# A gated graph network on one core: the first graph's load in two halves, two adjacency chunks issued by ScalarE, eight warm products for eleven

**Trace summary.** How to read it: one execution, slowest core, us unless ns; L and a number is a source line. 1 busy time by engine, 2 the same in 40 slices (tenths; PEclk the granted TensorE clock), 3 DMA queues, 4 the chain that set the end, 5 groups by cost and what they waited for, 6 DMA issues and landing times.

```text
span 911.6 us, 15393 instructions
## 1 busy us (share of the span) xinstructions
PE 904.8 (99%) x4915; PEld 788.5 (86%) x4915; DVE 778.4 (85%) x1594; ACT 541.8 (59%) x1042; POOL 28.4 (3%) x40
## 2 busy tenths in 40 slices
PE   9999999999999999999999999999999999999997
PEld 7888888888888888888888888888888888888886
DVE  7988689887898888988889788898888888888887
ACT  5565566656665566656665566656665566556654
POOL 0000000000000000000000000000000000000001
PEclk9999999999999999999999999999999999999999
DMA  6222112322123221331213311133122421221213
GB/s 230 93 93 81 58 47 93 116 93 70 47 92 126 81 69 46 113 118 69 69 46 126 127 46 69 65 118 116 46 69 79 129 92 46 87 74 48 70 47 116
DMA packets 78251, 77.98 MB, mean 86 GB/s; under 512 B 8592, under 2 KB 56720, under 8 KB 78224
## 3 DMA queue, kind: packets, MB, share of 16 engines
q1 hardware_dynamic: 78224, 77.63, 25.5%
HBM read 44.57 MB, written 33.03 MB: 85 GB/s over the span
## 4 chain that ended last, share of the span: by engine, by line
PE 99%; DVE 0%; DVEq 0%; issue 0%
PE ps_r L487 14%; PE ps_v L393 9%; PE ps_v L394 9%; PE ps_v L395 9%; PE ps_r L394 9%; PE ps_r L393 9%; PE ps_r L395 9%; PE ps_agg L440 7%; PE ps_agg L447 7%; PE ps_agg L442 7%; PE ps_agg L399 1%; PE ps_x L447 1%; PE ps_x L442 1%; PE ps_x L440 1%; PE ps_r L499 1%; PE ps_v L618 1%
## 5 line engine op out<-in xcount | busy, mean ns | idle before, releaser
L736 ACT ACTIVATE z<-ps_r,bias 128x512 f32<-128x512 f32 x96 | 66.3, 690 | 148.0 <-PE ps_r L395 147.8
L393 PE MATMUL ps_r<-a_head,w_head 128*128 128x512 f32 x376 | 146.3, 389 | 0.0
L394 PE MATMUL ps_r<-a_rest,w_head 128*128 128x512 f32 x376 | 146.3, 389 | 0.0
L395 PE MATMUL ps_r<-a_head,w_rest 128*128 128x512 f32 x376 | 146.3, 389 | 0.0
L440 PE MATMUL ps_agg<-adj_head,hn_head 128*128 128x256 f32 x552 | 144.6, 284 | 0.0
L442 PE MATMUL ps_agg<-adj_rest,hn_head 128*128 128x256 f32 x552 | 143.0, 281 | 0.0
L447 PE MATMUL ps_agg<-adj_head,hn_rest 128*128 128x256 f32 x552 | 110.9, 283 | 0.0
L442 PEld LDWEIGHTS ps_agg<-adj_rest,hn_head 128*128 128x128 f32 x552 | 104.8, 190 | 1.8
L440 PEld LDWEIGHTS ps_agg<-adj_head,hn_head 128*128 128x128 f32 x552 | 104.0, 188 | 1.8
L685 ACT COPY rh<-ps_agg 128x256 f32<-128x256 f32 x184 | 68.8, 374 | 52.3 <-PE ps_agg L447 49.6
L787 ACT ACTIVATE r<-ps_r,bias 128x512 f32<-128x512 f32 x96 | 66.2, 690 | 40.1 <-PE ps_r L395 39.6
(11 more groups left out here) (142 smaller groups left out, 1944.3 us busy)
## 6 DMA issues: line engine op xcount, KB each, us to landing
bounce<-v SPq DMA_DIRECT2D x94, 256.0 KB, 2.0
hn<-bounce SPq DMA_DIRECT2D x256, 64.0 KB, 2.0
x_all<-in_x SPq DMA_DIRECT2D x16, 512.0 KB, 3.4
xt<-in_x_t SPq DMA_DIRECT2D x16, 512.0 KB, 4.3
hn_ended<-bounce SPq DMA_DIRECT2D x120, 64.0 KB, 2.0
out<-x_all SPq DMA_DIRECT2D x15, 512.0 KB, 2.7
x_all<-in_w_t SPq DMA_DIRECT2D x3, 512.0 KB, 7.1
x_all<-in_adj_t SPq DMA_DIRECT2D x4, 256.0 KB, 4.5
```

The lines of the kernel that those rows point to most:

```text
L393: nc.tensor.matmul(acc, lhs_head, rhs_head, start=first, stop=False, skip_group_check=joins)
L394: nc.tensor.matmul(acc, lhs_head, rhs_rest, start=False, stop=False, skip_group_check=joins)
L395: return nc.tensor.matmul(acc, lhs_rest, rhs_head, start=False, stop=last, skip_group_check=joins)
L736: nc.scalar.activation(z[:, o, :], ps_r[:, o, :], ACT.Sigmoid, bias=bias[:, 0, o:o + 1]).then_inc(z_ready, 1)
```

**Timings so far.**

| What | us |
|---|---|
| Median of 3 runs (lowest to highest) | 913.35 (912.86 to 913.41) |
| Profiled execution, its own time | 913.5 |
| Its span in the profile | 911.6 |
| TensorE matmul busy (share of the span) | 904.8 (99%) |
| VectorE busy | 778.4 (85%) |
| ScalarE busy | 541.8 (59%) |

**Task.**

```python
# x: (16, 512, 256) f32, adj: (512, 512) f32, three steps
h = x
for _ in range(3):
    a = einsum('nm,bmd->bnd', adj, h)            # a_in and a_out are the same here
    av = concatenate([a, a], axis=-1)
    z = sigmoid(lin(av, w3) + lin(h, u3))
    r = sigmoid(lin(av, w4) + lin(h, u3))
    hv = tanh(lin(av, w5) + lin(r * h, u5))
    h = (1 - z) * h + z * hv
return layernorm(x + h)
```

**Patch.** Graph 0's x is stored in DRAM as two contiguous halves (feature half k first), and loaded by two transfers of 256 KB, with the adjacency's chunk 0 between them and chunk 2 behind. ScalarE issues chunks 1 and 3, behind its table load. VectorE makes head and rest of half 0, the rest of chunk 0, and then head and rest of half 1. TensorE takes chunk 0 with half 0 (three products), then chunk 0 with half 1, and then chunks 1 to 3, each with half 0 before half 1. The loads of the other graphs' x now read two pieces of 2 KB for each partition. The warm products go from 11 to 8, and the tile that they read is set first.

```diff
-WARM_PRODUCTS = 11
+WARM_PRODUCTS = 8
...
+        first_half_landed = sem("first_half_landed")
...  (SyncE)
             def load_x(pair, parity):
-                sp.dma_start(x_all[:, bass.ds(2 * pair + parity, 1), :],
-                             x[bass.ds(2 * pair + parity, 1), :, :].rearrange("b p f -> p b f"),
+                sp.dma_start(x_all[:, bass.ds(2 * pair + parity, 1), :].rearrange("p b (k f) -> p (b k) f", k=K),
+                             x[bass.ds(2 * pair + parity, 1), :, :, :].rearrange("b k p f -> p (b k) f"),
                              ).then_inc(x_landed[parity], 16)
...
-            load_x(0, 0)
-            for c in range(C):
+            def load_adjacency(c):
                 sp.dma_start(adj_raw[:, c, :], adj_dram[:, c, :]).then_inc(adj_landed[c], 16)
+
+            def load_first_x(k, landed):
+                part = slice(k * (C * D // K), (k + 1) * (C * D // K))
+                sp.dma_start(x_all[:, 0, part], x[0, k, :, :]).then_inc(landed, 16)
+
+            load_first_x(0, first_half_landed)
+            load_adjacency(0)
+            load_first_x(1, x_landed[0])
+            load_adjacency(2)
...  (TensorE)
             def first_aggregation():
+                pe.wait_ge(hn_head_ready, 2)
+                pe.wait_ge(adj_head_ready, 1)
+                aggregate(0, 0, hn_head, adj_head, first=True)
+                pe.wait_ge(hn_rest_ready, 2)
+                aggregate(0, 0, hn_rest, adj_head)
+                pe.wait_ge(adj_rest_ready, 1)
+                aggregate(0, 0, hn_head, adj_rest)
+
                 pe.wait_ge(hn_head_ready, 4)
-                for c in range(C):
+                aggregate(1, 0, hn_head, adj_head, first=True)
+                aggregate(1, 0, hn_head, adj_rest)
+                pe.wait_ge(hn_rest_ready, 4)
+                aggregate(1, 0, hn_rest, adj_head)
+
+                for c in range(1, C):
                     pe.wait_ge(adj_head_ready, c + 1)
                     for k in range(K):
-                        aggregate(k, c, hn_head, adj_head, first=c == 0)
-                    if c == 0:
-                        pe.wait_ge(hn_rest_ready, 4)
-                    for k in range(K):
+                        aggregate(k, c, hn_head, adj_head)
                         aggregate(k, c, hn_rest, adj_head)
-                    pe.wait_ge(adj_rest_ready, c + 1)
-                    for k in range(K):
+                        if k == 0:
+                            pe.wait_ge(adj_rest_ready, c + 1)
                         last = aggregate(k, c, hn_head, adj_rest, last=c == C - 1)
...  (ScalarE, behind the table load)
+            for c in (1, 3):
+                act.dma_start(adj_raw[:, c, :], adj_dram[:, c, :]).then_inc(adj_landed[c], 16)
...  (VectorE)
+            nc.vector.memset(a_head[:, 0, :].bitcast(mybir.dt.uint32), 0).then_inc(warm_ready, 1)
             nc.vector.memset(zero[:, :], 0.0).then_inc(zero_ready, 1)
-            nc.vector.memset(a_head[:, 0, :].bitcast(mybir.dt.uint32), 0).then_inc(warm_ready, 1)
-            x_head(0, 0)
-            x_rest(0, 0)
-            for c in range(C):
+            dve.wait_ge(first_half_landed, 16)
+            first_x_head(0)
+            first_x_rest(0)
+            adjacency_rest(0)
+            dve.wait_ge(x_landed[0], 16)
+            first_x_head(1)
+            first_x_rest(1)
+            for c in range(1, C):
                 adjacency_rest(c)
```

More of the change, by code:

```diff
@@ L892, in x_head, with first_x_head, first_x_rest @@
                                             1.0, None, ALU.mult).then_inc(hn_head_ready, 2)
+            def first_x_head(k):
+                nc.vector.tensor_scalar(plain_nodes(hn_head, k), node_rows(rows(0, 0), k, slice(0, C)), 1.0, None, ALU.mult
+                                        ).then_inc(hn_head_ready, 2)
+            def first_x_rest(k):
+                dve.wait_ge(hn_head_ready, 2 * k + 2)
+                rest(plain_nodes(hn_rest, k), node_rows(rows(0, 0), k, slice(0, C)), plain_nodes(hn_head, k)
+                     ).then_inc(hn_rest_ready, 2)
             def x_rest(pair, parity):
@@ L1305 @@
     arrays = {
-        "x": np.ascontiguousarray(x.reshape(B, P, C, K, Q, E).transpose(0, 1, 4, 3, 2, 5).reshape(B, P, -1)),
+        "x": np.ascontiguousarray(x.reshape(B, P, C, K, Q, E).transpose(0, 1, 4, 3, 2, 5).reshape(B, P, K, -1)
+                                  .transpose(0, 2, 1, 3)),
         "x_t": np.ascontiguousarray(x.reshape(B, P, C, D).transpose(0, 3, 2, 1).reshape(B, D, N)),
```

**Predicted.** TensorE was taken to bound the kernel from its first microseconds. A start 1.35 us earlier, less 0.68 for three slow products, left 0.65: 913.35 - 0.65 = 912.7 us, range 911.8 to 913.7.

**After the run.** The edit hardly moved the run time (+0.24%).

| What | before | changed |
|---|---|---|
| Median of 15 runs each, us | 913.39 (912.86 to 913.86) | 914.89 (914.21 to 918.29) |
| Ratio to before | | 1.0024 (95%: 1.0017 to 1.0031) |
| Profiled execution: its own time, its span | 913.5, 911.6 | 915.87, 914.0 |
| PE / DVE / ACT busy | 904.8 / 778.4 / 541.8 | 905.4 / 778.2 / 541.9 |

The change made the kernel slower, by 1.50 us at the medians; 912.7 was forecast. The runs spread wider too: nine of the fifteen lie at 914.21 to 914.91, four at 916.88 to 918.29.

The account below looks back on a forecast made before the run.

Parts of the forecast that it names:

- the first real product: At the kernel's start, TensorE's first product after the warm ones: to move from 6.57 to about 5.2, by 1.35 us.
- about half of that gain: First aggregation: 1.35 us hold about three slow products, which cost 0.68 us later; the aggregation ends 0.65 us sooner.
- the second gate: Behind the first aggregation: its VectorE and ScalarE chain starts about 0.7 us earlier, so it passes the gain on.
- the wait of 0.28 us: At the second gate: read as waiting for VectorE and ScalarE work that begins with the first half's head.
- the sum: Whole kernel: 913.35 - 0.65 = 912.7 us, counting only the gain at the end of the first aggregation.
- the steady units: The kernel after its start: claimed untouched, so the change can be worth only what it moves at the start.
- the term of three slow products: First aggregation: if the pace doubles at the same moment as before, three slow products cost 3 x 0.227 = 0.68 us later.
- The way to the slower side: Start: pace doubles some 4 us later, nine products cost 0.23 us more each; 914.8, or 915.4 with waiting; slower chance 0.05.

**Why the prediction was wrong.**

**The main cause.** Most of the loss, 0.95 of 1.50 us, came because the VectorE stream grew by two instructions, from 848 to 850, and not from how fast anything is loaded. The two are waits that taking x by halves needs. They brought VectorE's next instruction fetch, one packet of 8 KB, into the last store of the output (it used to start behind the end of the execution). Three of the store's packets then started only when the fetch was through (912.51), and the time from the issue of the last stores to the end, the tail, went from 3.13 to 4.08 us. Two otherwise useless one-column memsets on VectorE, put into the kernel before, gave the same tail (4.09) and 914.26 for 913.46 us; with two instructions moved off VectorE the changed kernel took 913.83 beside 913.84 for the kernel before, with a tail of 3.14. In ten profiled executions, each of another kernel, the tail was long in just the four with 850 instructions. The Trainium skill, "Runtime: NRT & Kernel Launch", section "Instruction fetch mechanics", states that each sequencer fetches its program through a DMA queue of its own, in blocks of 16 KiB, and that crossing such a boundary is mostly hidden. The traces agree that the fetches use the DMA engines (q8 and q14 are listed as instruction queues), but VectorE's packet here is 8 KB, and where it met the last store it was not hidden: 0.95 us. Why two instructions move the fetch from 4.3 us behind the issue of the last stores to 2.3 us behind it is not shown.

**What was right.** The prediction let the first real product start at 5.2 for 6.57; it was 5.24 in the chain. It let about half of that gain go again, because the product's pace doubles at about 7 us, and kept 0.65 at the end of the aggregation. The profiled execution kept 0.32 there, as the state products start at 12.00 for 12.32. It had short stops that the forecast put at nothing (products 0.34 us apart at 7.04, say, where the fast pace is 0.23), some 0.6 us in all. Another 0.15 came at the second gate, where the forecast said only that the gain passes on. It took the wait of 0.28 us there for one on VectorE and ScalarE; its row names no engine, only "issue". At the first bounce (each unit stores its state to DRAM and reads it back; the first such store is at 29.38 us before) the lead was 0.47, and its nearness to 0.65 is in part luck.

**The step that failed: the sum ended at the start.** It was 913.35 - 0.65, on the ground that the steady units are untouched and pass a lead on. Two things broke this. First, the end of the kernel was not in the sum at all, since nothing was edited there; it costs 0.95 in the profiled execution of every kernel with the longer VectorE stream. Second, the lead is no fixed number, because the pace does not double at a fixed moment, as the term of three slow products assumed. Three kernels with the same eleven warm products and first products as before, started at the same 1.50 us without a stop, stood at -0.55 (x in two pieces), +0.29 (ScalarE's two issues) and -0.48 (two memsets) at the first bounce. Their products went at the fast pace from 5.88, 7.65 and 5.93 us on, those of the kernel before from 7.15. A lead of 0.47 read from one execution is inside that spread, and the median of the changed kernel without its longer tail, 913.83 for 913.84, has no gain in it that can be measured.

**The way to the slower side** was named as a late doubling of the pace behind a gap (914.8 or 915.4), with a chance of 0.05. A loss of that kind does occur, though by a fall of the clock after it had risen: with x in whole loads again, half 1 of graph 0 landed 5.52 us after its issue, TensorE stood 1.45 us, the granted clock fell to 0.51 about 1.3 us after it had gone on, and the first bounce was 2.30 us behind. That execution took 917.07, where the changed kernel has four of its fifteen runs (916.88 to 918.29). Whether those four are the same event is not shown, since none of them was profiled. Their mean granted clocks fit for three (0.997 or 0.998, as in the four slow runs with whole loads) and not for the slowest (0.999). It does not make the median: eleven warm products in place of eight, beside VectorE's shorter stream, gave 913.97 for 913.83.

**What stays open.** The changed kernel lost 1.50 us at the medians, the tail explains 0.95, and 0.80 was reproduced with the kernel before. In its profiled execution 1.7 us went in units 2 and 3, where the pieces of the bounce landed late (3.25 us for a median of 2.0) and TensorE waited. Neither x in two pieces alone (913.40) nor ScalarE's queue alone (913.68) brought that into the kernel before. With SyncE issuing all it was absent too, in an execution (914.44) whose whole loss is the tail, and so it was with x in whole loads. The kernel before with two memsets lost 0.7 us in one unit near 860 us, for a reason that is open as well. Whether such a loss belongs to the change or to single executions was not settled. With the two instructions moved off VectorE the changed kernel was level with the kernel before of its own group, but 1.06 us, not 1.50, below its own earlier median. That move also put ScalarE's issues 0.6 us earlier, and that part was not tried alone.

**What to carry to other kernels.**

For a change worth less than a microsecond, compare the two kernels at fixed marks through the whole trace (the first bounce, the last, the last store, the end) before telling a story about the edited lines: one subtraction at each mark showed here a lead of 0.47 behind the edited part, and 0.95 lost where nothing was edited. Do not take a lead of one execution for a gain: unedited starts differed by up to 0.84 us among themselves, by the moment at which TensorE's pace doubled. When a time moves and no mark in the working part explains it, look in the DMA view of the last transfer for an instruction queue, and compare the lengths of the engines' streams. Two instructions more or fewer can decide it; that is cheap to test, and cheap to mend by moving one or two small instructions to an idle engine.

**What the runs showed of the hardware that was not expected.**

- One packet of instructions (8 KB, q14, 0.31 us) beside a store of 256 KB went with a few late packets of that store: in all four such executions the first of them started within 0.01 us of the fetch's end. The end of the execution came late with them: 3.11 to 3.19 us without the fetch, 4.07 to 4.18 with it.
- The moment at which TensorE's pace doubles differs between executions with the same products from 1.50 us on: products were 0.23 us apart and no longer 0.43 from 5.88 us on in one, from 7.15 and 7.65 in others, and the first bounce moved by 0.84 us with it.
- Larger fetches (16 KB, q8) fall into the bounces of units 2 and 3 in both kernels, and one of the eight issues there takes much longer: eight issues take 4.77 us with such a fetch and 3.67 without, in the kernel before. It was in the slack before; that the fetch is what holds the issue was not tested.
- TensorE's clock fell back to 1.2 GHz (granted clock 0.51 from 9.0 to 12.3 us) after it had run two products at the fast pace and then stood for 1.45 us, although it was at work again for over a microsecond when the clock fell. Products were at 0.43 us for 0.23 in that stretch.
